# A fused graph layer: the mixing product of the next block behind the first expert product of its step

**Trace summary.** How to read it: one execution, slowest core, us unless ns; L and a number is a source line. 1 busy time by engine, 2 the same in 40 slices (tenths; PEclk the granted TensorE clock), 3 DMA queues, 4 the chain that set the end, 5 groups by cost and what they waited for, 6 DMA issues and landing times.

```text
span 1750.1 us, 35828 instructions
## 1 busy us (share of the span) xinstructions
PE 1569.5 (90%) x11799; PEld 1270.3 (73%) x11799; DVE 1168.4 (67%) x4349; ACT 815.8 (47%) x2067; POOL 1200.2 (69%) x1223
## 2 busy tenths in 40 slices
PE   1289989999989369999999999999999999999998
PEld 1066666668778248888878888888788888888877
DVE  9744444446554147777777777777777777777775
ACT  4744545444433115545454444545444554444443
POOL 1277777777777777777777777777777777777300
PEclk9999999999999569999999999999999999999999
DMA  6656656665555833444444444444443444444200
GB/s 210 214 174 184 187 179 189 183 193 155 149 141 153 265 111 114 123 124 124 124 124 124 122 125 123 124 125 122 123 120 116 118 122 124 119 123 121 78 19 9
DMA packets 140498, 239.69 MB, mean 137 GB/s; under 512 B 26638, under 2 KB 94654, under 8 KB 140318
## 3 DMA queue, kind: packets, MB, share of 16 engines
q0 software_dynamic: 58128, 158.81, 32.4%
q1 hardware_dynamic: 82190, 78.59, 14.0%
HBM read 205.21 MB, written 32.09 MB: 136 GB/s over the span
## 4 chain that ended last, share of the span: by engine, by line
PE 36%; DVE 30%; POOL 18%; issue 11%; ACT 2%; DMA 1%; DVEq 0%; POOLq 0%
POOL sb_ring L697 18%; PE ps_expert L993 9%; PE ps_hidden L982 7%; PE ps_proj L920 5%; DVE sb_small L1250 3%; PE ps_proj L947 3%; DVE sb_arena L1708 3%; PE ps_proj L950 2%; DVE sb_small L1254 2%; PE ps_hidden L873 2%; PE ps_zone L757 2%; DVE sb_arena L1607 1%; DVE sb_small L1615 1%; DVE sb_arena L1617 1%; DVE sb_arena L1605 1%
## 5 line engine op out<-in xcount | busy, mean ns | idle before, releaser
L697 POOL DMA_INDIRECT sb_ring<-xn_table,sb_idx x1211 | 1191.8, 984 | 437.4 <-issue 413.8
L993 PE MATMUL ps_expert<-sb_arena,sb_stage 128*128 128x256 f32 x1568 | 414.7, 387 | 16.1 <-DVE sb_arena L1708 15.2
L982 PE MATMUL ps_hidden<-sb_arena 128*128 128x128 f32 x3136 | 424.0, 278 | 0.0
L982 PEld LDWEIGHTS ps_hidden<-sb_arena 128*128 128x128 f32 x3136 | 398.6, 192 | 29.4 <-issue 14.0
L1172 ACT ACTIVATE sb_stage<-ps_hidden,sb_b_col 128x128 f32<-128x128 f32 x784 | 243.4, 362 | 277.3 <-PE ps_hidden L982 276.7
L993 PEld LDWEIGHTS ps_expert<-sb_arena,sb_stage 128*128 128x128 f32 x1568 | 267.5, 190 | 43.4 <-issue 22.7
L1708 DVE SCALAR_TENSOR_TENSOR sb_arena<-ps_expert,sb_stage,sb_arena 128x256 f32<-128x256 f32 x392 | 189.2, 483 | 53.0 <-PE ps_expert L993 37.9
L1437 DVE TENSOR_TENSOR sb_lo_onehot<-sb_iota,sb_lo_pairs 128x768 f16<-128x768 f16 (+1 forms) x128 | 67.2, 525 | 216.9 <-PE ps_expert L801 148.8
L811 PE MATMUL ps_zone<-sb_arena,sb_adjacency 128*121 128x256 f16 x784 | 189.3, 275 | 0.5 <-ACT sb_adjacency L1095 0.5
L813 PE MATMUL ps_zone<-sb_arena,sb_adjacency 128*121 128x257 f16 x784 | 189.6, 276 | 0.0
L1095 ACT ACTIVATE sb_adjacency<-ps_expert 128x275 f16<-128x275 f32 (+1 forms) x234 | 95.5, 421 | 64.0 <-PE ps_expert L801 63.6
(11 more groups left out here) (186 smaller groups left out, 2198.8 us busy)
## 6 DMA issues: line engine op xcount, KB each, us to landing
sb_ring<-xn_table,sb_idx POOLq DMA_INDIRECT x1211, 2.8
keys_values<-sb_stage SPq DMA_DIRECT2D x49, 256.0 KB
sb_stage<-keys_values SPq DMA_DIRECT2D x96, 128.0 KB, 2.8
sb_sums<-x SPq DMA_DIRECT2D x7, 896.0 KB, 11.2
sb_stage<-x SPq DMA_DIRECT2D x49, 128.0 KB
xn_transposed<-sb_stage SPq DMA_DIRECT2D x49, 128.0 KB, 2.7
sb_arena<-xn_transposed SPq DMA_DIRECT2D x49, 128.0 KB
sb_arena<-x SPq DMA_DIRECT2D x49, 128.0 KB
```

Source lines behind the costliest of these rows:

```text
L697: pool.indirect_dma_start(ring3[:, place, 0:2 * D], None, table, bass.IndirectOffsetOnAxis(tile_idx, 0)).then_inc(signal, 16)
L982: mm = pe.matmul(hidden[e % 2][:, j * P:(j + 1) * P], w1_sb[:, e, c, j * P:(j + 1) * P], halves(tokens_t[b % 2])[:, c, :], start=c == 0, s ...
L993: mm = pe.matmul(expert[e % 2][:, 0:D], halves(act_h[e % len(act_h)])[:, c, :], w2_sb[:, e, c, :], start=c == 0, stop=c == KC - 1, skip_gr ...
```

**Timings so far.**

- time, median of 3 runs: 1750.6 us (1749.08 to 1752.95)
- the profiled execution's own time: 1752.14 us
- its span in the trace: 1750.1 us
- TensorE busy: 1569.5 us (90%)
- VectorE busy: 1168.4 us (67%)
- ScalarE busy: 815.8 us (47%)
- GpSimd busy: 1200.2 us (69%)
- between 900 and 1600 us: TensorE, VectorE, ScalarE busy: 682.52, 542.76, 345.54 us of 700
- granted TensorE clock there: 1.00

**Task.**

```python
xn = layernorm(x)
neigh_sum = segment_sum(xn[src], dst)                    # 200000 edges
h = concat([xn, neigh_sum / maximum(deg, 1)])
gnn = relu(h @ W + b); gnn = gnn / maximum(norm(gnn), 1e-12)
q, k, v = split(xn @ Wqkv)                               # 8 heads of 32
q = softmax(q, axis=-1) * SCALE; k = softmax(k, axis=nodes)
context = einsum('bhnd,bhne->bhde', k, v)
mix = layernorm_gamma(einsum('bhde,bhnd->bhne', context, q) @ Wout)
x = x + gnn + mix
t = layernorm(x)
combine = weights of the top 2 of softmax(t @ router_w.T), else 0
out = t
for e in range(8):
    y = gelu(t @ w1[e] + b1[e]) @ w2[e] + b2[e]
    out = out + combine[:, e:e+1] * y
return x + out
```

**Change tried.** In step 2 of every block but the last, `mix(m + 1)` no longer stands first, ahead of `turn_combine(m)` and `up(m, 2)`; it stands behind both. Nothing else is changed, on no other engine.

```diff
@@ -1022,12 +1022,12 @@
                 if e == 0:
                     route(m)
                 if e == 2:
-                    if nxt:
-                        mix(m + 1)
                     turn_combine(m)
                 if e == 3:
                     add_b2(m)
                 up(m, e)
+                if e == 2 and nxt:
+                    mix(m + 1)
                 turn_zones(PLACED_AT[m, e])
                 if e == 1 and nxt:
                     turn_q(m + 1)
```

**Outcome.** The kernel now needs 4.9% more time.

The changed kernel takes 1837.86 us (median; 1835.23 to 1840.37) against 1751.45 us for the kernel before, measured beside it. The ratio is 1.0494, with a 95% interval of 1.0474 to 1.0515: 86.4 us, or 1.80 us for each of the 48 blocks whose order changed. The two programs have the same instructions on every engine. The waits over the whole execution show where the time is.

A forecast was written before the change was run, and what follows sets the result against it. It took the chain from mix through VectorE to the adding and back to TensorE as the bound: take_parts 1.8 to 1.9 us later, some 0.2 back, 1.6 us times 48: 77 us, about 1826 us, between 1796 and 1848.

The forecast's parts named there:

- a wait for the weights would open: TensorE ahead of the combine turn, now first: idles some 0.75 us more until VectorE finishes the weights.
- the chain through VectorE carries the delay one for one: Mix to take_parts, VectorE's work, adding of experts, back to TensorE: take_parts 1.8 to 1.9 us later delays the block nearly equally.
- 0.2 us for gaps: VectorE behind take_parts: some 0.2 us of the delay comes back in small idle gaps.
- the idle time ahead of the projection's split gives nothing back: VectorE's 1.45 us a block before the next projection's split recovers nothing; that projection stands behind delayed second products.
- the expert product ahead of the mix costs 0.9 us a block: TensorE, step 2: the first expert product, 0.9 us, now stands ahead of the mix and delays its end.
- The idle time and the turn: TensorE ahead of the expert product: some 0.75 us more idling for the weights, plus the combine turn's 0.1 us.
- the other side: VectorE loop has over 2 us slack in most blocks; only the wait ahead of the mix fills: about 1742 us; faster 0.03.

**Why the prediction was right in sum and wrong in its shares.**

**The main cause.** The mix was moved behind the turn of the combine weights, whose last operation VectorE starts about 7.9 us after the start of the projection on TensorE, in both kernels (medians 7.91 us before and 7.88 us after). Before, TensorE made the mix, 1.8 us of work that needs no weights, in the last part of that time. Now it stands idle there, 1.4 us in each of 48 blocks, 69.4 us in all, and only then makes the turn, the expert product and the mix. TensorE works in program order and can't take the mix first. With the turn alone put back behind the mix, and the expert product of that step left ahead of it, the kernel took 1752.56 us, 1.0 us more than the kernel before; with the turn alone ahead of the mix it took 1816.74 us, 65.1 us more. The whole change costs 86.4 us.

The Trainium skill, "PSUM — Partial Sum Buffer", section "Engine vs sequencer instructions", says that a weight load can overlap running matmuls, but that the matmuls themselves start and complete in program order. This trace agrees: TensorE idled 48 times ahead of the turn, and never took the mix first, though in every block between 700 and 1700 us the queries that the mix needs had been read out 0.8 us or more before the weights were ready (in one block at 1262.79, 0.9 us before the turn began).

**That a wait for the weights would open: right, and too small.** The forecast was 0.75 us more idle time in a block, from one block of the kernel before, counted from the place where the mix began there. Of the 44 blocks between 700 and 1700 us that block is one of the three with the smallest distance: from the mix's start to the end of the weights' last operation it is 0.75 to 1.27 us, 1.06 us in the mean, and the turn starts 0.14 us after that end, which the forecast left out. Together that is 1.20 us. Measured: 69.4 us of waits for the weights, less the 12.5 us of waits ahead of the mix that are gone, or 1.19 us in each of 48 blocks.

**That the chain through VectorE carries the delay one for one: wrong.** The prediction took the later start of take_parts, 1.8 to 1.9 us, as the cost, less 0.2 us for gaps. VectorE's wait for the mix did grow by 106.8 us, or 2.2 us a block, but the time grew by 1.8 us. The runs show two loops. One is the projection, VectorE's weights, the turn, the expert product, the mix, and then TensorE's own work up to the next projection: the new idle time enters it in full. With the turn alone ahead of the mix the time grew by 65.1 us while the wait for VectorE's adding stayed as it was (14.6 against 15.2 us). The other loop goes from the mix through VectorE's chain to the second expert products. It adds only what TensorE waits for it: 21.9 us more than before the change.

The two stretches of a block show the same (means of the blocks between 700 and 1650 us). From the projection's start to the mix's it took 7.13 us before and 9.34 us in the changed kernel, 2.21 us more; from there to the next projection 15.45 and 14.98 us. So 0.47 us came back, because the turn and the expert product no longer stand behind the mix. With only the expert product moved ahead of the mix, the mix came 0.54 us later and 0.49 us came back: VectorE waited 18.7 us more for the mix, and the time grew by 1.0 us. And with the last Newton step left out of VectorE's reciprocal square roots, 1.1 us of its chain in each block and 53 us in all, the changed kernel gained 35.2 us: the wait for the adding fell by 33.2 us, to 3.9 us, and the second stretch from 14.98 to 14.29 us, while the idle time ahead of the turn was 71.4 us.

**That the idle time ahead of the projection's split gives nothing back: right.** It is 75.3 us in both kernels.

**That the expert product ahead of the mix costs 0.9 us a block: too large.** With the turn ahead of both it makes the difference between 1816.74 and 1837.86 us, 21.1 us or 0.44 us a block. With the turn behind the mix it makes 1.0 us in all: it fills TensorE's wait for the read of the queries (12.5 us before), and the wait for VectorE's adding grows by 17.4 us.

**The sum.** 1.6 us a block was forecast and 1.80 us measured, 1826 against 1837.86 us, inside the range. That it came so near was luck, as two errors worked against each other. The idle time and the turn were put at 0.85 us a block, and the kernel with the turn alone ahead of the mix lost 1.36 us (65.1 us over 48 blocks); the expert product was put at 0.9 us, for VectorE's chain to carry in full, and it cost 0.44 us.

**That the other side would not come true: right, but slack was not what decided.** The other side gave the loop through VectorE over 2 us of slack and came to about 1742 us. The loop didn't have it: the same shorter VectorE chain took 26.2 us off the kernel before, and its stretch from the mix to the next projection fell from 15.45 to 14.95 us. That also shows that TensorE, busy 97.5% of the main stage, was not the limit alone. But with all the slack asked for, TensorE would still have waited for the weights: the 65.1 us came with no more waiting for VectorE's adding than before. Extra work on TensorE tells the two kernels apart: 43 us of it, put in front of the mix in the kernel before and of the turn in the changed one, cost 16.3 us there and nothing that can be told here. Of the 26.2 us, 15.2 us are the waits for the adding; most of the rest is seen as 6.4 us less busy time of TensorE and one wait at the start that is 2.9 us shorter.

**What to carry to other kernels.**

Before moving work on an engine that keeps program order, look at what the instruction that now comes first waits for, and when that arrives. Independent work ahead of a late operand is a filler, and its own length says little of what moving it costs; here nearly the whole loss hung on one short transpose of 0.3 us, and the same move with that transpose kept behind the filler cost 1 us. How long the wait would be has to be read from many blocks: the one block read here was among the three lowest of 44.

An engine that is 97% busy can still stand in a loop with another. A delay counts in a loop only beyond that loop's slack, and work moved from behind a product to ahead of it gives a part back: read the waits of the engine that carries the order, not its consumer's, for the bill.

**What the runs showed that was not expected.**

Work can be added to a busy engine for nothing that can be told. TensorE is busy 86% of the changed kernel's span, and 637.78 of the 700 us from 900 to 1600 us, yet 49 more products of 0.87 us left its time as it was (1833.57 us against 1837.86 us, intervals overlapping), at a granted clock of 1.00 from 900 to 1600 us in both. And a matmul that comes right behind an idle stretch is longer in the trace: the turn's median is 301 ns in the changed kernel, where it stands behind a wait, and 273 ns in the kernel before. So waits seem to cost more than their idle time. From the kernel before to the changed one, TensorE's busy time rose by 12.7 us with 58 more waits. With the shorter VectorE chain it fell by 6.4 us in the kernel before, where the waits for the adding went from 36 to none, and by 4.2 us in the changed one, where they went from 69 to 12. That is 0.1 to 0.2 us for a wait, an estimate from modelled ends; no run took it apart.
